# A graph network's second convolution: the edge sums formed as rows instead of transposed

**Profile.** The page is one execution under the profiler, slowest core; times in us unless marked ns, Lnnn a source line. Parts: engine busy times, 40 slices in busy tenths (PEclk is TensorE's granted clock), DMA queues, the critical chain, the costliest instruction groups (busy, mean ns, idle before and its releaser), DMA issues. The chain is left out here.

```text
span 7073.7 us, 109269 instructions
## 1 busy us (share of the span) xinstructions
PE 4748.6 (67%) x24346; PEld 3931.8 (56%) x24346; DVE 4888.2 (69%) x17010; ACT 3005.2 (42%) x6446; POOL 3363.7 (48%) x3190
## 2 busy tenths in 40 slices
PE   3850003999989987769999899997758881002443
PEld 3310002777768877658888799997546671002333
DVE  5770003988867885769999788883459965446998
ACT  0000002888855752435555444442533325552554
POOL 0077776777647203432222222216505425775777
PEclk5555556999978987999999999996989985555555
DMA  2000002666545543658777656654535545542555
GB/s 59 1 2 1 1 1 65 193 189 188 180 142 151 180 133 116 192 173 268 248 251 253 214 199 198 205 176 146 165 100 176 173 156 164 146 137 88 179 178 158
DMA packets 644590, 1051.14 MB, mean 149 GB/s; under 512 B 207848, under 2 KB 217017, under 8 KB 644188
## 3 DMA queue, kind: packets, MB, share of 16 engines
q1 hardware_dynamic: 510876, 786.19, 33.9%
q0 software_dynamic: 133312, 261.08, 13.7%
HBM read 627.62 MB, written 420.63 MB: 148 GB/s over the span
## 5 line engine op out<-in xcount | busy, mean ns | idle before, releaser
L936 POOL DMA_INDIRECT rows<-t_p,srcpos x396 | 441.2, 1114 | 538.7 <-POOLq L138 271.8
L1071 PE MATMUL pa<-hot,rows 128*128 128x128 f32 x792 | 107.1, 279 | 682.6 <-DMA rows<-in_x_dram,src 682.6
L1106 ACT ACTIVATE aT<-pa 128x512 f32<-128x512 f32 x99 | 58.7, 593 | 1075.9 <-PE pa L1071 1075.9
L936 POOL DMA_INDIRECT rows<-t_z,srcpos x198 | 223.4, 1128 | 581.4 <-PE pa L2303 438.0
L1071 PEld LDWEIGHTS pa<-hot,rows 128*128 128x128 f32 x792 | 106.5, 196 | 688.3 <-DMA rows<-in_x_dram,src 682.9
L936 POOL DMA_INDIRECT rows<-t_xz,srcpos x198 | 202.0, 1020 | 591.1 <-PE pa L2072 502.9
L1289 POOL DMA_INDIRECT got<-t_scores,srcpos x396 | 420.0, 1061 | 123.9 <-issue 123.6
L936 POOL DMA_INDIRECT rows<-t_x,srcpos x198 | 198.2, 1001 | 554.3 <-POOLq L138 377.5
L1151 DVE MEMSET sc<- 128x16 f32 x6 | 0.2, 72 | 664.7 <-PEq L138 664.7
L2669 PE MATMUL pg<-rows,hot 128*128 128x256 f32 x396 | 237.0, 702 | 312.7 <-DVE ag L2717 299.8
L929 PE MATMUL po<-wpT,yT 128*128 128x256 f32 x1584 | 386.8, 388 | 28.2 <-DVE zh L2218 26.9
(11 more groups left out here) (553 smaller groups left out, 17370.8 us busy)
## 6 DMA issues: line engine op xcount, KB each, us to landing
t_x<-x SPq DMA_DIRECT2D x396, 256.0 KB, 2.0
t_p<-p SPq DMA_DIRECT2D x297, 256.0 KB, 2.2
phi<-t_p SPq DMA_DIRECT2D x198, 256.0 KB, 2.7
plo<-t_p SPq DMA_DIRECT2D x198, 256.0 KB
slotb<-t_slotrow SPq DMA_DIRECT2D x66, 576.0 KB, 3.9
t_xz<-x SPq DMA_DIRECT2D x99, 256.0 KB
xhi<-t_x SPq DMA_DIRECT2D x99, 256.0 KB
t_z<-zhi SPq DMA_DIRECT2D x99, 256.0 KB
```

The costliest lines, as they stand in the source:

```text
L936: pool.indirect_dma_start(out[:, j, :], None, table, bass.IndirectOffsetOnAxis(idx[:, m * GT + j:m * GT + j + 1], 0), bounds_check=table.s ...
L1071: last = pe.matmul(pa[:, c, j, :], rows[s][:, j, c * P:(c + 1) * P], hot[h][:, j, :], start=True, stop=True)
L1106: act.activation(aT[s][:], pa[:], ACT.Copy).then_inc(turned_a, 1)
```

**Old kernel.**

- median of three runs: 7059.54 us (7056.56 to 7060.04)
- the profiled execution, its own time: 7075.43 us
- its span in the trace: 7073.7 us
- the changed stage, first to last sum on TensorE: 4008.9 to 4766.0 us
- 4200 to 4600 us: TensorE busy: 399.92 us, granted clock 1.00
- 4200 to 4600 us: VectorE busy: 332.68 us
- 4200 to 4600 us: VectorE waiting for the product in po (line 2401): 52.7 us, 39 times
- 4200 to 4600 us: ScalarE, GpSimd busy: 169.56 us, 113.57 us

**Reference program.**

```python
def _gcn_conv(x, edge_index, edge_weight, W, b):
    row = concat([edge_index[0], loop]); col = concat([edge_index[1], loop])
    deg = segment_sum(ew, col); dis = rsqrt(deg)
    norm = dis[row] * ew * dis[col]          # a self loop weighs dis**2
    h = x @ W.T
    out = segment_sum(h[row] * norm[:, None], col)
    return out + b
...
h = layer_norm(x); h = gcn_conv(h); x = x + relu(h); out = x @ Wp.T + bp
```

**Patch.** The one-hot matrix becomes the stationary operand and the gathered rows the moving one, so that the sums come out as rows (nodes on partitions, 256 features along the columns) in a bank pg. VectorE reads pg, adds the carry from the tile before (one scalar per lane, wlane), into ag; then it adds dis2 times the node's own row, into u. TensorE transposes u, and ScalarE copies the transpose into aT. The diagonal matrices own are gone, as is the carry by columns. The relu now works in place. The steps behind have a lag of two steps more.

```diff
 def sums(t):
     ...
-    for c in range(2):
-        for j in range(GT):
-            cs = slice(c * P, (c + 1) * P)
-            pe.matmul(pa[:, c, j, :], rows[r][:, j, cs], hot[s][:, j, :], start=True, stop=False)
-            last = pe.matmul(pa[:, c, j, :], zin[r][:, j, cs], own[s][:, j, :], start=False, stop=True)
+    need(pe, carry_done, t, back=1)
+    for j in range(GT):
+        last = pe.matmul(pg[:, j, :], hot[s][:, j, :], rows[r][:, j, :], start=True, stop=True)
     last.then_inc(summed, 1)
+
+def transposes_u(t):
+    need(pe, selfed, t)
+    need(pe, turned_a, t, back=1)
+    turn_over(pe, pu, u[t.slot(R)], ident).then_inc(turned_u, 1)
...
-in_turn(pe, [(17, 0, products3), (15, 0, transposes3), (10, 0, products2), (8, 0, transposes2), (4, 0, products), (1, 0, sums)])
+in_turn(pe, [(19, 0, products3), (17, 0, transposes3), (12, 0, products2), (10, 0, transposes2), (6, 0, products), (4, 0, transposes_u),
+             (1, 0, sums)])
...
 def copies_a(t):
-    need(act, summed, t)
+    need(act, turned_u, t)
     need(act, product, t, back=R)
-    need(act, carry_done, t, back=2)
-    act.activation(aT[t.slot(R)][:], pa[:], ACT.Copy).then_inc(turned_a, 1)
+    act.activation(aT[t.slot(R)][:], pu[:], ACT.Copy).then_inc(turned_a, 1)
...
 def hots(t):
     ...
-        dve.tensor_scalar(own[s][:, j, :], g["ident"][:], g["dis2"][:, t.tile(j)], None, ALU.mult)
         last = dve.tensor_scalar(hot[s][:, j, :], g["iota"][:], g["slot"][:, t.tile(j)], g["norm"][:, t.tile(j)],
                                  ALU.is_equal, ALU.mult)
...
 def carries(t):
-    need(dve, turned_a, t)
+    s, before = t.slot(R), t.before().slot(R)
+    need(dve, summed, t)
     need(dve, carry_done, t, back=1)
-    last = yield from carried(dve, steps, g["wside"], aT[t.slot(R)], aT[t.before().slot(R)], t)
-    last.then_inc(carry_done, 1)
+    need(dve, selfed, t, back=2)
+    mark = steps.mark(dve.scalar_tensor_tensor(ag[s][:, 0, :], ag[before][:, GT - 1, :], g["wlane"][:, t.tile(0)], pg[:, 0, :],
+                                               ALU.mult, ALU.add))
+    yield
+    steps.wait(mark)
+    dve.scalar_tensor_tensor(ag[s][:, 1, :], ag[s][:, 0, :], g["wlane"][:, t.tile(1)], pg[:, 1, :],
+                             ALU.mult, ALU.add).then_inc(carry_done, 1)
+    yield
+    need(dve, carry_done, t)
+    landed(dve, in_z, t, 16)
+    need(dve, turned_u, t, back=R)
+    for j in range(GT):
+        last = dve.scalar_tensor_tensor(u[s][:, j, :], zin[t.slot(RG)][:, j, :], g["dis2"][:, t.tile(j)], ag[s][:, j, :],
+                                        ALU.mult, ALU.add)
+    last.then_inc(selfed, 1)
...
-in_turn(dve, [(18, 0, p1s_), (13, 0, coefs), (11, 0, joins), (9, 0, residuals), (7, 0, ys), (5, 0, biases), (3, 0, addends), (3, 0, carries),
+in_turn(dve, [(20, 0, p1s_), (15, 0, coefs), (13, 0, joins), (11, 0, residuals), (9, 0, ys), (7, 0, biases), (5, 0, addends), (2, 0, carries),
               (0, 0, hots)], steps, links=(4, 0))
```

More of the change, by code:

```diff
@@ L2242, in second_gcn_phase @@
         rows, zin, y6in, x2in = ([ph.sb(f"{k}{s}", row) for s in range(RG)] for k in ("rows", "zin", "y6in", "x2in"))
-        add, t_, r_, y7, z_, x3, p1 = ([ph.sb(f"{k}{s}", row) for s in range(R)] for k in ("add", "t", "r", "y7", "z", "x3", "p1"))
+        add, t_, y7, z_, x3, p1 = ([ph.sb(f"{k}{s}", row) for s in range(R)] for k in ("add", "t", "y7", "z", "x3", "p1"))
         sc = [ph.sb(f"sc{s}", [P, GT, SCORES]) for s in range(R)]
-        hot, own = ([ph.sb(f"{k}{s}", [P, GT, P]) for s in range(R)] for k in ("hot", "own"))
+        hot = [ph.sb(f"hot{s}", [P, GT, P]) for s in range(R)]
+        ag, u = ([ph.sb(f"{k}{s}", row) for s in range(R)] for k in ("ag", "u"))
         aT, yT, xT = ([ph.sb(f"{k}{s}", [P, 2, GT, P]) for s in range(R)] for k in ("aT", "yT", "xT"))
         lane = Lane(ph, "lo", R)
-        pa, py, px = (ph.ps(n, [P, 2, GT, P]) for n in ("pa", "py", "px"))
-        po, po2 = ph.ps("po", row), ph.ps("po2", row)
+        pu, py, px = (ph.ps(n, [P, 2, GT, P]) for n in ("pu", "py", "px"))
+        pg, po, po2 = (ph.ps(n, row) for n in ("pg", "po", "po2"))
         po3 = ph.ps("po3", [P, GT, BANK])
@@ L2252, in second_gcn_phase @@
         out_x3, out_p1, out_sc = (ph.ring(n, R) for n in ("out_x3", "out_p1", "out_sc"))
-        residual = ph.sem("residual")
+        residual, turned_u, selfed = (ph.sem(n) for n in ("residual", "turned_u", "selfed"))
         (hotted, summed, turned_a, carry_done, product, biased, rectified, added, turned2, copied2, product2, joined, made, turned3,
@@ L2270, in loads @@
                 def loads(t):
-                    need(sp, summed, t, back=RG)
+                    need(sp, selfed, t, back=RG)
                     load(sp, z7s, zin, in_z, t, 0)
@@ L2285, in store_p1 @@
                     store(sp, scs, sc, out_sc, t, 0)
-                in_turn(sp, [(0, 0, loads), (15, 0, store_x3), (19, 0, store_p1)])
+                in_turn(sp, [(0, 0, loads), (17, 0, store_x3), (21, 0, store_p1)])
                 all_stored(sp, out_x3, out_p1, out_sc)
@@ L2295, in sums @@
                     landed(pe, got, t, 16 * GT)
-                    landed(pe, in_z, t, 16)
                     need(pe, hotted, t)
-                    need(pe, turned_a, t, back=1)
-                    for c in range(2):
-                        for j in range(GT):
-                            cs = slice(c * P, (c + 1) * P)
-                            pe.matmul(pa[:, c, j, :], rows[r][:, j, cs], hot[s][:, j, :], start=True, stop=False)
-                            last = pe.matmul(pa[:, c, j, :], zin[r][:, j, cs], own[s][:, j, :], start=False, stop=True)
-                    last.then_inc(summed, 1)
+                    need(pe, carry_done, t, back=1)
+                    for j in range(GT):
+                        last = pe.matmul(pg[:, j, :], hot[s][:, j, :], rows[r][:, j, :], start=True, stop=True)
+                    last.then_inc(summed, 1)
+                def transposes_u(t):
+                    need(pe, selfed, t)
+                    need(pe, turned_a, t, back=1)
+                    turn_over(pe, pu, u[t.slot(R)], ident).then_inc(turned_u, 1)
                 def products(t):
-                    need(pe, carry_done, t)
+                    need(pe, turned_a, t)
                     need(pe, biased, t, back=1)
@@ L2349, in relus @@
                     need(act, biased, t)
-                    need(act, added, t, back=R)
-                    act.activation(r_[s][:], t_[s][:], ACT.Relu).then_inc(rectified, 1)
+                    act.activation(t_[s][:], t_[s][:], ACT.Relu).then_inc(rectified, 1)
                 def stds(t):
@@ L2363, in outs @@
                     scaled(act, x3[s], z_[s], lane.coef[s]).then_inc(made, 1)
-                in_turn(act, [(16, 0, copy(px, xT, turned3, product3, copied3)), (14, 0, outs), (12, 0, stds),
-                              (9, 0, copy(py, yT, turned2, product2, copied2)), (6, 0, relus), (2, 0, copies_a)])
+                in_turn(act, [(18, 0, copy(px, xT, turned3, product3, copied3)), (16, 0, outs), (14, 0, stds),
+                              (11, 0, copy(py, yT, turned2, product2, copied2)), (8, 0, relus), (5, 0, copies_a)])
             @block.vector
@@ L2370, in _ @@
                 for s in range(R):
-                    dve.memset(aT[s][:], 0.0)
+                    dve.memset(ag[s][:], 0.0)
                 dve.memset(t_[0][:], 0.0).then_inc(zeroed, 1)
@@ L2399, in biases @@
                     need(dve, product, t)
-                    need(dve, rectified, t, back=R)
+                    need(dve, added, t, back=R)
                     dve.tensor_tensor(t_[s][:], po[:], add[s][:], ALU.add).then_inc(biased, 1)
@@ L2407, in ys @@
                     need(dve, turned2, t, back=R)
-                    dve.tensor_tensor(y7[s][:], r_[s][:], y6in[t.slot(RG)][:], ALU.add).then_inc(added, 1)
+                    dve.tensor_tensor(y7[s][:], t_[s][:], y6in[t.slot(RG)][:], ALU.add).then_inc(added, 1)
                 def residuals(t):
```

**Estimate beforehand.** TensorE set the pace before; after, VectorE's 7.4 us turns plus an exposed 2.9 us stall make 69.5 us a loop against 71.1. Loop bodies win 14, unrolled turns 8, lag costs 3: about 20 us, 7040 us, range 7012 to 7072.

**Effect.** The kernel needs nearly the same time, 0.39% more.

The kernel became slower: 7084.07 us median of six runs (7075.17 to 7087.75), where the kernel before took 7055.27 us (six runs) beside it. The ratio is 1.0039, with a 95% interval of 1.0026 to 1.0052. The profiled execution took 7082.99 us, with a span of 7081.0 us. From the first to the last bias step on VectorE the changed stage took 759.7 us before (4016.9 to 4776.6) and 783.9 us after (4018.4 to 4802.3): 24 us more, most of the 28.8 us between the two medians.

A forecast was written before the change was run, and what follows sets the result against it.

The forecast's parts named there:

- TensorE's share: Second convolution: replacing the 1.79 us sums by 0.86 and adding 0.44 of transposes takes TensorE from 7.9 to 7.4 us a turn.
- VectorE's work: Second convolution: VectorE's work a turn goes from 6.6 us to 7.1, after operations removed and added.
- its standing: VectorE's three new steps follow one another with little between; with less won back from short operations, 7.4 us a turn estimated.
- the short operations that went: VectorE's own diagonals (0.56 us a turn) and carries on two columns (0.68); less than 1.24 really won back, as they overlapped.
- the four new ones: Four row operations VectorE gains a turn, at 0.435 us each, 1.74 in all.
- The stall: VectorE stands 2.9 us at its first instruction of each nine-turn loop body; hidden by TensorE's queue today, no longer after.
- The way to slower: VectorE's chain first sum, second sum, own row exposes waits: 8.0 us a turn plus 2.9 a loop, near 7090; slower 0.14.

**Why the prediction was wrong.**

It forecast 7040 us, faster, in a range of 7012 to 7072; the kernel took 7084.07 us, 0.39% slower (0.26 to 0.52%).

**The main cause.** The change takes half a microsecond of a turn off TensorE, and thereby hands the pace to VectorE, whose turn is 7.83 us, of which 0.7 us is standing between operations that depend on one another; and it puts on the path a stall of some 3.1 us at the head of a loop body that used to be hidden. A loop body of nine turns went from 71.2 us to 74.4 us. With the same operations put in an order that fills the dependent steps, and nothing else changed, the kernel is faster than before (ratio 0.9968), although the stall is still there; with the stage written out in place of the loop, it is faster too (0.9973); with both, 0.9945. Writing out takes the stall away and also shortens the standing, from 7.83 to 7.64 us a turn, so no run took the stall away alone. An estimate from the measured turn, 9 x 7.83 = 70.5 us a body against 71.2, says that standing without the stall would have come out about even or slightly faster. By these numbers it took both to make the loss.

**TensorE's share was right.** The prediction made a turn 7.9 - 1.79 + 0.86 + 0.44 = 7.4 us. In the kernel with both costs removed TensorE is without a gap, and turns come 7.41 us apart; with the own row left out they come 7.41 or 7.42 us apart wherever TensorE sets the pace.

**VectorE's work came out right, its standing did not.** From durations the prediction got 7.1 us of work a turn; with the dependent steps filled VectorE does a turn in 7.12. Part of that is luck: read from start to start, the short operations that went had held VectorE for 0.92 us and not 1.24, and the four new ones hold it for 1.57 and not 1.74. For the overlap of the short operations and the standing of the new ones together it added 0.3 us, and called 7.4 an estimate. That is the step that failed: the turn took 7.83 in the loop and 7.64 where the code is written out. Three gaps make up 0.63 us of the 0.71 that reordering won back. The first sum and the second each hold the engine for 0.60 us in the loop body where 0.40 would do, and the norm statistics hold it for 0.90 where 0.67 would do. The third of these was not even thought of: before, the column carries stood in that gap, so taking them away opened it. Nine turns at 7.83 in place of 7.4 are 3.9 us of the 4.9 by which the loop body was missed (74.4 against 69.5); the other 1.0 is the stall and what follows it.

The Trainium skill, in VectorE: DVE Perf Modes, section The DRAIN you can't avoid, says of eight copies in a row that a semaphore after each costs nothing extra, and its section Rules for kernel authors advises to mind the count of chained operations, not of semaphores. The traces here differ where an operation waits for the one just in front of it: for the two sums that costs 0.1 us each in written-out code and 0.2 in a loop body, for the norm 0.23 in either, and filling those waits was worth 0.7% of the kernel. The measurement decides.

**The stall was seen and judged rightly.** The prediction said that VectorE stands at its first instruction of a loop body, that TensorE's queue hid it, and that it would not be hidden any more. Written out, the kernel before gains nothing (0.9997, 0.9988 to 1.0007), and the kernel after gains 0.7% (from 1.0039 to 0.9973). It was priced at 2.9 us a body; it is 3.1, with two more waits of 0.3 before the addition of the own row in the two turns behind it, and there are eight of them and not nine, since the first body has none. And the gain of writing out has a second part that the prediction did not have: a dependent step takes 0.51 us and not 0.60.

The Trainium skill, in Runtime: NRT & Kernel Launch, section Instruction fetch mechanics, says that a taken branch to an instruction outside the small window that the engine holds makes it wait for a fetch. The stall's place, at the first instruction of every body but the first (0.16 us there), and its end when the loop goes agree with that; no run here shows the fetch itself.

**The way to slower was named, with too small a chance.** The prediction gave as the strongest way to slower that the chain from the first sum over the second to the own row exposes its waits, at 8.0 us a turn and 7090 us. That is in the main what happened, at 7.83 and 7084: two of the three gaps are that chain's, the third, at the norm, is not. It got 0.14, where the traces before already held the sign: with VectorE at an estimated 69.5 us and TensorE before at 71.1 a body, 0.2 us a turn was the whole margin, and the new code puts the three parts of the carries into a step where nothing can come between them.

**What to carry to other kernels.**

When work moves from the bounding engine to one that is nearly as busy, add up that engine's turn from start to start, dependent steps and loop head included, not from busy times: here 7.1 us of work were 7.83 us of turn. Put independent operations between an operation and the one that reads it; three yields that reorder the operations turned this loss of 0.39% into a gain of 0.32%. And look at what idle time the bounding engine hides today, and at what an operation about to be removed was filling, since both return when the bound changes.

**What was not expected of the hardware.**

After TensorE had stood 2.9 us for VectorE, its granted clock fell for a while. Three stretches of 8 us at a loop head after the change (stretch, length, TensorE busy and instructions, granted clock, DMA share, GB/s):

```profile
4412.00:4420.00 8.00, 6.99 (x37) 1.00 0.49 154
4420.00:4428.00 8.00, 5.50 (x20) 0.79 0.57 189
4428.00:4436.00 8.00, 8.00 (x47) 1.00 0.45 144
```

The product in the second of them took 3.33 us where it takes 1.9 at full clock:

```profile
4422.50 3.33 PE L929 MATMUL po<-wpT,yT 128*128 128x256 f32 x8 [2.91 <-DVE z L2437]
```

Here, then, a stall of VectorE also slowed TensorE for some microseconds; 0.79 is a mean over a stretch at both levels, 1.2 and 2.4 GHz. It did not come each time: after three of the eight stalls the clock stayed at 1.00. It adds little in the changed kernel, where VectorE sets the pace: the bodies measured behind stalls of either kind took 74.1 to 74.5 us, but for one of 75.5, behind the stall after which the clock stayed low longest. With the own row left out, where TensorE sets the pace, it cost some 1.7 us a body (71.4 against 69.7). And the sum that reads PSUM takes no longer than the same operation on SBUF alone (474 to 479 ns against 475).
